# A selective-scan kernel on one core: order of the B and C loads, lag of the sums, and slots of the gates

**Profiler page.** The page is one execution under the profiler, slowest core; times in us unless marked ns, Lnnn a source line. Parts: engine busy times, 40 slices in busy tenths (PEclk is TensorE's granted clock), DMA queues, the critical chain, the costliest instruction groups (busy, mean ns, idle before and its releaser), DMA issues.

```text
span 17496.0 us, 198937 instructions
## 1 busy us (share of the span) xinstructions
PE 15152.8 (87%) x33842; PEld 5676.7 (32%) x33842; DVE 16748.0 (96%) x18597; ACT 12367.2 (71%) x16724; POOL 13684.8 (78%) x14673
## 2 busy tenths in 40 slices
PE   1776889999988989889888988899989998999888
PEld 0332333333333333333333333333333333333333
DVE  8887999999999999999999999999999999999999
ACT  0112777777777777777777777777777777777776
POOL 0001888888888888888888888888888888888887
PEclk9898888889888888998988899898898889888898
DMA  4333888888888888888888888888888888888887
GB/s 174 111 116 121 293 291 293 288 295 293 290 292 289 291 288 296 291 294 291 293 291 290 292 291 295 289 293 291 294 291 291 291 290 295 292 292 289 291 293 262
DMA packets 1353751, 4807.98 MB, mean 275 GB/s; under 512 B 157016, under 2 KB 157536, under 8 KB 1337312
## 3 DMA queue, kind: packets, MB, share of 16 engines
q1 hardware_dynamic: 1317856, 4673.21, 78.7%
q0 software_dynamic: 35840, 134.23, 3.0%
HBM read 4571.69 MB, written 167.77 MB: 271 GB/s over the span
## 4 chain that ended last, share of the span: by engine, by line
PE 26%; DVE 22%; issue 20%; POOL 16%; ACT 14%; DMA 1%; DVEq 1%; POOLq 0%; ACTq 0%; SPq 0%
POOL arena L419 13%; DVE arena L1123 12%; PE PS L877 12%; ACT arena L657 5%; DVE arena L1075 4%; PE PS L799 2%; PE PS L772 2%; PE PS L874 2%; DVE PS L1114 2%; ACT xn L559 1%; PE PS L847 1%; POOL rlu L425 1%; PE PS L854 1%; ACT vab L569 1%; PE PS L807 1%
## 5 line engine op out<-in xcount | busy, mean ns | idle before, releaser
L419 POOL TENSOR_TENSOR arena<-arena 128x512 f32<-128x512 f32 x8192 | 10550.8, 1292 | 1045.5 <-DVE arena L1123 996.6
L1123 DVE TENSOR_TENSOR_SCAN arena<-arena,init,PS 128x512 f32<-128x512 f32 x8192 | 10415.7, 1271 | 0.0
L877 PE MATMUL PS<-arena,ident 128*128 128x512 f32 x16384 | 8231.1, 639 | 3.5 <-POOL arena L419 3.2
L657 ACT ACTIVATE arena<-dt,aneg 128x512 f32<-128x512 f32 x8192 | 5457.4, 713 | 590.9 <-DVE arena L1123 568.5
L1114 DVE TENSOR_TENSOR PS<-arena,PS 128x512 f32<-128x512 f32 x8192 | 5547.0, 677 | 294.1 <-DMA arena<-bc_scratch 177.4
L877 PEld LDWEIGHTS PS<-arena,ident 128*128 128x128 f32 x16384 | 3216.7, 204 | 4877.0 <-issue 3771.0
L413 POOL TENSOR_TENSOR init<-arena,keepc 128x2 f32<-128x2 f32 x4096 | 777.8, 190 | 943.4 <-DVE arena L1123 941.9
L840 PE MATMUL PS<-yn,wfc 64*128 64x512 f32 x1536 | 759.2, 853 | 677.2 <-POOL yn L448 677.2
L393 POOL DMA_DIRECT2D x_scratch<-arena x64 | 48.4, 756 | 1587.5 <-DVEq L1079 1536.5
L753 PE MATMUL PS<-arena,dgw 128*128 128x512 f32 x2048 | 941.4, 620 | 322.4 <-DVE dgw L1061 177.7
L799 PE MATMUL PS<-xn,wconv 128*128 128x512 f32 x2048 | 990.1, 606 | 123.2 <-ACT vab L569 123.2
(11 more groups left out here) (159 smaller groups left out, 14419.4 us busy)
## 6 DMA issues: line engine op xcount, KB each, us to landing
arena<-bc_scratch SPq DMA_DIRECT2D x8192, 512.0 KB, 5.5
xn<-xn SPq DMA_DIRECT2D x512, 128.5 KB, 4.5
arena<-in_x SPq DMA_DIRECT2D x64, 1024.0 KB, 4.7
x_scratch<-arena POOLq DMA_DIRECT2D x64, 1024.0 KB, 4.6
xl<-x_scratch SPq DMA_DIRECT2D x128, 512.0 KB, 7.3
fin<-x_scratch POOLq DMA_DIRECT2D x128, 512.0 KB, 9.8
out_y<-fin SPq DMA_DIRECT2D x128, 512.0 KB, 6.1
arena<-in_x SPq DMA_DIRECT2D x48, 1152.0 KB, 5.0
```

The lines of the kernel that those rows point to most:

```text
L419: pool.tensor_tensor(prod[:, r, :], hst[:, r, :], crep[:, q % RING, :], ALU.mult).then_inc(q_prod, 1)
L657: act.activation(decay[:, q % DEEP, :], dt[:, j, c * T:(c + 1) * T], ACT.Exp, scale=aneg[:, n:n + 1]).then_inc(q_exp, 1)
L877: pe.matmul(PS[:, Y_BANK, :], ident[:, :], prod[:, q % DEEP, :], start=False, stop=(n == NS - 1), skip_group_check=True).then_inc(q_sum, 1)
L1123: dve.tensor_tensor_scan(hst[:, q % DEEP, :], decay[:, q % DEEP, :], PS[:, drive_bank(q), :], init[:, q:q + 1], ALU.mult, ALU.add).then_in ...
```

**Timings so far.**

- time, median of three runs: 17490.39 us
- profiled execution: 17497.52 us, span 17496.0 us
- VectorE busy: 16748.0 us (96%)
- TensorE busy: 15152.8 us (87%), mean granted clock 0.898
- GpSimd busy: 13684.8 us (78%)
- ScalarE busy: 12367.2 us (71%)
- DMA in the scan stage: 8 tenths busy, about 290 GB/s

**Computes.**

```python
x = x + L0(_gn(x))
x = x + L1(_gn(x))

# L1, per chunk of 64 channels (DI = 128 inner channels, NS = 16 states)
xz = x @ W_in.T
xc, z = (xz[..., :DI], xz[..., DI:])
xc = silu(depthwise_conv4(xc) + b_conv)
x_dbl = xc @ W_xproj.T
dt = softplus(x_dbl[..., :RK] @ W_dt.T + b_dt)
Bm, Cm = x_dbl[..., RK:RK + NS], x_dbl[..., RK + NS:]
a  = exp(dt[..., None] * A)
bx = dt[..., None] * Bm[:, :, None, :] * xc[..., None]
h  = a_t * h + bx_t                    # scan over the 16384 positions
y  = einsum('bdn,bn->bd', h, c_t)      # sum over the 16 states
y  = (y + xc * D_par) * silu(z)
# then W_outp, layer norm, fc1, gelu, fc2, skip, W_out, batch norm, silu
```

**Modification.** SyncE's `load_bc` is split in `load_b` and `load_c`. In each step SyncE now issues the B load of group g and then the C load of group g - 1; the C load of a unit's last group stands in the next unit, behind the first B load there. LAG goes from 4 to 3: TensorE's program has each sum one slot earlier against its other steps, which all keep their slots. The three sums that open a chunk thus stand at slots 5 and 21 instead of 6 and 22, and within a slot the sums come ahead of the other steps. The gates of VectorE, at slots LAG + 1 = 5 (second chunk of the half before) and 21 (first chunk of this half), move to slots 6 and 20.

```diff
--- before.py
+++ after.py
@@ -31,12 +31,12 @@
 RING, RGRP = 8, 2
 NGRP = RING // RGRP
 DEEP = 8
-LEAD_DRV, LEAD_EXP, LAG = 1, 6, 4
+LEAD_DRV, LEAD_EXP, LAG = 1, 6, 3
 DBANKS, DU_BANK, Y_BANK, W_BANK, V_BANK = 3, 3, 4, 5, 7
 
 F_Z, F_ZC, F_CONV, F_SILU, F_BC, F_BCC, F_DT, F_ABS, F_E, F_LN = 0, 1, 2, 7, 8, 9, 10, 11, 12, 14
 F_X1, F_X2, F_DTS = 13, 17, 19
-B_YZ, B_OUTP, B_YMC, B_YVAR, B_YRSTD, B_YN = LAG + 1, 9, 10, 11, 13, 15
+B_GATE, B_OUTP, B_YMC, B_YVAR, B_YRSTD, B_YN = (20, 6), 9, 10, 11, 13, 15
 B_FC1, B_GELU, B_FC1L, B_FC2, B_XI, B_XK = 18, 20, 21, 24, 26, 29
 U_HAT, U_MEAN, U_SQ, U_VAR, U_RSTD, U_XG, U_XN, U_XN1 = 2, (3, 5), (4, 6), 7, 8, (11, 30), 13, 31
 U_WOUT, U_FIN, U_RES = 29, 31, 3
@@ -288,19 +288,25 @@
 
             sp.wait_ge(s_c, 1)
 
-            def load_bc(u, g):
+            def load_ring(u, g, w):
+                rep, loaded, used = ((brep, q_bload, q_drv), (crep, q_cload, q_prod))[w]
                 q = g * RGRP
                 j, c, n = q // NQ, q // NS % 2, q % NS
                 r = g % NGRP
-                if q % NQ == 0:
+                if q % NQ == 0 and w == 0:
                     sp.wait_ge(p_bcst, 16 * (2 * u + j + 1))
                     sp.sem_inc(q_turn, 1)
-                for rep, loaded, used, w in ((brep, q_bload, q_drv, 0), (crep, q_cload, q_prod, 1)):
-                    if not (isinstance(u, int) and u == 0 and q < RING):
-                        sp.wait_ge(used, u * (2 * NQ) + (q - RING + RGRP))
-                    sp.dma_start(rep[:, r * RGRP:(r + 1) * RGRP, :].rearrange("p r t -> p (r t)"),
-                                 bcd[j, c, w, n:n + RGRP, :].rearrange("(a r) t -> a (r t)", a=1).to_broadcast(
-                                     [P, RGRP * T])).then_inc(loaded[r], 16)
+                if not (isinstance(u, int) and u == 0 and q < RING):
+                    sp.wait_ge(used, u * (2 * NQ) + (q - RING + RGRP))
+                sp.dma_start(rep[:, r * RGRP:(r + 1) * RGRP, :].rearrange("p r t -> p (r t)"),
+                             bcd[j, c, w, n:n + RGRP, :].rearrange("(a r) t -> a (r t)", a=1).to_broadcast(
+                                 [P, RGRP * T])).then_inc(loaded[r], 16)
+
+            def load_b(u, g):
+                load_ring(u, g, 0)
+
+            def load_c(u, g):
+                load_ring(u, g, 1)
 
             def store_out(b, t, u):
                 sp.wait_ge(u_res, u * 16 + 16)
@@ -345,7 +351,12 @@
 
             def turn(b, t, v):
                 for g in range(whole):
-                    load_bc(v + 1, g)
+                    if g:
+                        load_b(v + 1, g)
+                        load_c(v + 1, g - 1)
+                    else:
+                        load_b(v + 1, 0)
+                        load_c(v, whole - 1)
                     beside(v + 1, g)
                     if g == late:
                         store_out(b, t, v)
@@ -355,7 +366,9 @@
             bc_store(0, 0)
             shift(0, 1)
             for g in range(whole):
-                load_bc(0, g)
+                load_b(0, g)
+                if g:
+                    load_c(0, g - 1)
                 beside(0, g)
             with sp.Fori(0, NB - 1) as b:
                 with sp.Fori(0, UPB) as t:
@@ -363,6 +376,7 @@
             with sp.Fori(0, UPB - 2) as t:
                 turn(NB - 1, t, sp.snap(t + (NB - 1) * UPB))
             turn(NB - 1, UPB - 2, NU - 2)
+            load_c(NU - 1, whole - 1)
             store_out(NB - 1, UPB - 1, NU - 1)
             sp.wait_ge(u_out, 16 * (NU + 1))
 
@@ -1139,9 +1153,9 @@
                             drive_q(u + du, q)
                         if exists(u):
                             scan_q(u, j * NQ + s)
-                        if s == B_YZ and exists(bu):
+                        if s == B_GATE[1] and exists(bu):
                             y_gate(bu, bj, 1)
-                        if s == NS + B_YZ and exists(u):
+                        if s == B_GATE[0] and exists(u):
                             y_gate(u, j, 0)
 
             emit(-1)
```

**Predicted.** VectorE was taken to set the pace in the scan stage. A new wait of 2.9 us a unit less 2.35 us removed, times 128 units, gave +70 us: 17560 us, range 17350 to 17740 us.

**After the run.** Run time went up by 3.9%.

| | before | after |
|---|---|---|
| time, median | 17500.94 us | 18187.69 us |
| ratio | | 1.0392 (95% interval 1.037 to 1.0414) |
| span of the profiled execution | 17496.0 us | 18195.1 us |
| VectorE busy | 96% | 95% |

The change made the kernel 687 us slower, 5.4 us on each of the 128 units. VectorE's lines (count, busy and mean, then idle time before and its releasers) answer to the earlier trace rows.

The account below looks back on a forecast made before the run.

Parts of the forecast that it names:

- The centring: TensorE's second centring, behind the diagonal matmul and three sums, ends at 8983.4 instead of 8976.05 us, putting ScalarE 7.3 us later.
- The scans' wait for decays: VectorE at slot 21: the scan waits for ScalarE's late decay, about 2.9 us a unit, after a slack of 3.1 us.
- The B rows: VectorE's wait for B rows still landing, 177.4 us in all, should go as the B load passes the C load.
- The gates' wait: VectorE's wait for the last sum ahead of a gate, 122.9 us, should go: sum one slot sooner, gate one later.
- the later gate: In the second half, where no centring stands behind it, it costs about 1 us of ScalarE's slack.
- The expected gain of 300 us: VectorE's waits for B rows and at the gate both vanish, removing 300 us, 2.35 us a unit.

**Why the prediction was wrong in size, though right in direction.**

The prediction was 17560 us, in a range of 17350 to 17740 us, with slower as the likeliest way. The kernel took 18187.69 us, against 17500.94 us before.

**Main cause.** On TensorE, the change of the lag from 4 to 3 put the diagonal matmul and the first three sums of a unit ahead of the second centring, the step that prepares the next unit's input. They wait for a gate that had moved from slot 5 to slot 6. The centring came late, ScalarE behind it, and VectorE's scans waited for ScalarE's decays. With the centring alone moved one slot up, ahead of those sums, the changed kernel took 17626.6 us: 561 of 687 us came back, and the scans' wait fell from 436.8 to 12.2 us. The moved gates carry the rest. With the centring moved up and the gates also back at slots 21 and 5 it took 17461.6 us, another 165 us less (the kernels before, run beside the two, differ by 10 us), and VectorE's multiply dt*x, busy 944.3 us until then, took 358.3 us. How much the gates cost while the centring stays behind the sums was not tried.

**The centring, predicted 7.3 us late: right.** ScalarE's wait for it grew from 390.5 us in all (longest 4.6 us) to 1445.5 us (longest 11.3 us), which is 8.2 us a unit.

**The scans' wait for decays, predicted 2.9 us a unit at slot 21: near in size, in part at another place.** It measured 436.8 / 128 = 3.4 us: 2.1 us at slots 20 and 21, and 1.3 us at slot 14, where no wait had been foreseen. It fell to 12.2 us in all with the centring moved up.

**The B rows, predicted to be waited for no more: right.** 177.4 us became 1.3 us. The same reordering of the loads is worth far more beside the new lag and gates: with the old order there, the wait for B rows was 588.7 us and the time 18569.6 us.

**The gates' wait, predicted to go: half right.** It fell from 122.9 to 63.8 us. The gate that had waited, 119.6 us at slot 5 of the second half, waits no more at slot 6. But the other gate, moved a slot forward from 21 to 20, waits 61.1 us where it had not waited. With lag 4 and the gates at 20 and 6 the wait was 412.8 us.

**The step that failed: the sum had no term for GpSimd and dt*x.** The prediction followed the reordering to ScalarE's decays only, and gave the later gate a price of about 1 us of ScalarE's slack and none in time. But GpSimd waits for ScalarE as well: at its first softplus step 132.1 us before and 728.8 us after, and at the scaling of the next unit's input 25.5 and 684.2 us. It falls behind, then runs products without a gap, and VectorE's multiply dt*x, with both inputs in SBUF, doesn't get in. It was busy 481.5 us before and 960.6 us after: 479 us, 3.7 us a unit, more than the term of the scans. The worst took 6.6 us, until the last of a row of GpSimd instructions had ended.

That GpSimd's row holds it was shown by making GpSimd pause in front of two products of each unit until dt*x was done: the longest fell to 2.07 us, the sum to 650.9 us, and the kernel took 17782.9 us, 405 us less. The drives, with one input in PSUM and as many GpSimd instructions beside them, stay at 675 ns in the mean.

What keeps dt*x long is the later gate rather than the centring. With the centring alone moved up GpSimd's wait at the scaling is gone (25.6 us), but its wait at the softplus step is 937.6 us and dt*x stays at 944.3 us; with the gates back as well these two are 352.6 and 358.3 us. The way from the gate to GpSimd shows where the gates alone were moved, at lag 4 and with the new order of loads: TensorE's wait for the gate, ahead of the diagonal matmul, grew from 80.0 to 275.2 us, and in one unit the projection of B and C and GpSimd's softplus step behind it both came 1.8 us later. ScalarE's silus, which also depends on a gate, did not. The long dt*x needs the lag of 3 besides: at lag 4 it took 479.3 us with the same gates.

The Trainium skill, in "SBUF — State Buffer", section "Who interferes with whom", states that a VectorE instruction with two SBUF inputs contends with a GpSimd instruction that reads SBUF, that one with at most one SBUF input does not outside the two-port modes, and that whichever is issued first holds the shared ports for its whole instruction while the other blocks. The trace agrees that dt*x is blocked and the drives are not. By that rule the delay would be at most the rest of one GpSimd instruction, an estimate of some 1.3 us from the 1.27 us that a product takes here. A dt*x of 1.71 us before fits that, but 6.60 us, across three further products and a multiply, does not: here the measurement decides.

**The expected gain of 300 us was not there to be had singly.** With SyncE's new order alone 177 us of waits vanished and 40 us of time: the gates took 88 us of it and dt*x 66 us. With the lag of 3, the centring moved up and the gates back, the gates wait 3.1 us and dt*x takes 358.3 us, close to its bare work, and yet the kernel stands at 17461.6 us, beside 17457.7 us with SyncE's new order alone. The scans there wait 389.5 us for decays, by the mechanism of the late centring once more: the diagonal matmul and three sums wait for the gate of slot 21 and now stand ahead of the last part of fc1, ScalarE's gelu waits 1827.0 us for that part (553.4 us before), and the decays behind it come late. This is read from the trace; moving that part was not tried. GpSimd, TensorE and ScalarE run so close behind VectorE here that a wait taken off comes back at another place.

**What to carry to other kernels.**

When a step moves in an in-order program, list every step that it now stands in front of, and follow each delayed step to all engines that wait for it, not just to the first one that reaches the bottleneck: here the path over GpSimd cost as much as the one over the scans. When sums that open a chunk wait for a gate, what stands behind them in the program inherits that wait: the centring, the projections and a part of fc1 all did. Look for loss in the mean time of an instruction as well as in the waits: here a VectorE multiply with both inputs in SBUF, grown beside a busy GpSimd, was a wait under another name. And when engines run close behind one another, price a removed wait by the slack of the next one, not by its own length.

**What the runs showed of the hardware.**

- VectorE's multiply of two SBUF tiles (128x512, fp32) takes 0.67 us alone and up to 6.63 us while GpSimd runs instructions with SBUF inputs without a gap. In one unit it ended 0.57 us after the last of them, and in another 0.56 us after the single product that a pause let it sit out. The trace books all of that as the instruction's duration.
- A pause of GpSimd ahead of two of 64 products made the whole kernel 405 us faster. Why dt*x sometimes gets in after one GpSimd instruction (1.71 us in the kernel before) and sometimes only after several was not settled.
